# Expert rows that carry their token number and gates: one scatter per chosen expert in a two-layer perceiver kernel

### What is the reference?

```python
def _L1_ffn_ref(x, gate_w, bias, W1, W3, W2, sw1, sw3, sw2):
    D = 256; I = 128; E = 32; K = 4; T = 2 * 512
    C = 2 * T * K // E
    X = x.reshape(-1, D)
    logits = (X @ gate_w.T).astype(jnp.float32)
    scores = jax.nn.sigmoid(logits)
    _, idx = jax.lax.top_k(scores + bias[None, :], K)
    w = jnp.take_along_axis(scores, idx, axis=-1)
    w = w / jnp.clip(jnp.sum(w, axis=-1, keepdims=True), 1e-12, None)
    eid = idx.reshape(-1)
    onehot = (eid[:, None] == jnp.arange(E)[None, :]).astype(jnp.int32)
    pos = jnp.take_along_axis(jnp.cumsum(onehot, axis=0) - 1, eid[:, None], axis=1)[:, 0]
    valid = pos < C
    posc = jnp.minimum(pos, C - 1)
    Xrep = jnp.repeat(X, K, axis=0)
    xe = jnp.zeros((E, C, D), x.dtype).at[eid, posc].add(jnp.where(valid[:, None], Xrep, 0))
    h = jax.nn.silu(jnp.einsum('ecd,edi->eci', xe, W1)) * jnp.einsum('ecd,edi->eci', xe, W3)
    ye = jnp.einsum('eci,eid->ecd', h, W2)
    gflat = jnp.where(valid, w.reshape(-1), 0)
    yrows = ye[eid, posc] * gflat[:, None]
    out = yrows.reshape(-1, K, D).sum(axis=1)
    return out + jax.nn.silu(X @ sw1.T) * (X @ sw3.T) @ sw2.T

x = x + _L0_xattn_ref(...); x = x + _L0_attn_ref(...); x = x + _L0_ffn_ref(...)
x = x + _L1_xattn_ref(...); x = x + _L1_attn_ref(...)
x = x + _L1_ffn_ref(_layernorm(x, axis=-1), ...)
```

### What was edited?

An expert row now has 289 elements in place of 256: the normalized token, its number (int32 bits) and all its 32 gates. The table `places`, its scatters, its four loads and the arithmetic of its entries go. An expert's result is scaled with column D + 1 + e of its rows, and the add takes its destinations from column D. Unused places hold the number of a spare row and gates of zero. The experts' rows get six buffers in place of two, the results four in place of two; a row buffer is free once the add of its expert has landed.

```diff
 UNITS = 8
 QUADS = UNITS // 2
 ADDERS = 2
+ROW = D + 1 + E
+ROW_BUFFERS = 6
+OUT_BUFFERS = 4
 
 class Tile:
...
 ALIBI_ATTN = NORM + ["qkv_ps", ("qkv", 5), "spread", "scores_ps", "alibi", "max"] + SOFTMAX
 ROUTE = (NORM + ["up_ps", ("exp", 2), ("plus1", 2), ("inverse", 2), ("scores", 2), ("top", 2), "index", "index_f",
                  ("hot", 4), ("chosen", 2), "weight", "total", "guarded", "over_total", "gates", "pos_ps",
-                 ("hot_pos", 2), "pos", ("limits", 5), ("places", 3), "put"])
+                 ("hot_pos", 2), "pos", ("limits", 4), ("places", 2), "put"])
 
 def listed(text):
...
             return nc.dram_tensor(name, shape, dt, kind="Internal").ap()
 
-        expert_in = scratch("expert_in", (E * CAP, D))
-        places = scratch("places", (E * CAP, 2), I32)
+        expert_in = scratch("expert_in", (E * CAP, ROW))
         out_odd = scratch("out_odd", (TILES * P + CAP, D))
 
...
 
         xc = sb("xc", [P, 2, D])
         xnC, xnTC = sb("xnC", [P, D]), sb("xnTC", [P, DC, P])
-        xnM = sb("xnM", [P, 2, D])
+        xnM = sb("xnM", [P, 2, ROW])
         stC = sb("stC", [P, 16])
         vC = sb("vC", [P, PAIRS, 2 * HD + 1])
         qTC = sb("kTC", [P, DC, P])
...
         seen = sb("seen", [P, E], BF16)
         rt = sb("rt", [P, 8, TOPK])
         token = const("token", [P, 1], a["c_token"])
-        row_meta = sb("row_meta", [P, 2, TOPK, 2], I32)
         put = sb("put", [P, 2, TOPK], I32)
         part = sb("part", [P, 2, D])
 
...
         scattered = [sem(f"scattered{n}") for n in range(2)]
 
         late = Area(raw)
-        ex_x, ex_y = late.cut(2, KC, D), late.cut(2, KC, D)
         ex_xT, ex_h = late.cut(2, DC, CAP), late.cut(2, 2, CAP)
         late = Area(cx[:].rearrange("p u k d -> p (u k d)"))
         ex_w13, ex_w2 = late.cut(2, DC, 2 * EI, dt=BF16), late.cut(2, D, dt=BF16)
-        ex_meta = late.cut(E * KC, 2, dt=I32)
+        late_rows = [Area(w[:].rearrange("p c n -> p (c n)")) for w in (wq, wkT)]
+        ex_x = [late_rows[n // 3].cut(KC, ROW) for n in range(ROW_BUFFERS)]
+        ex_y = Area(wv[:].rearrange("p c n -> p (c n)")).cut(OUT_BUFFERS, KC, D)
         late = Area(cxT[:].rearrange("p u c b k -> p (u c b k)"))
         ex_w13f, ex_w2f = late.cut(2, DC, 2 * EI), late.cut(3, D)
 
...
         alib = Chain(sem("alib"), ALIBI_ATTN)
         route = Chain(sem("route"), ROUTE)
 
-        ex_in = [sem(f"ex_in{n}") for n in range(2)]
+        ex_in = [sem(f"ex_in{n}") for n in range(ROW_BUFFERS)]
         ex_w_in = [sem(f"ex_w_in{n}") for n in range(2)]
-        ex_meta_in = sem("ex_meta_in")
         ex_weights = Signal(sem("ex_weights"), 1)
         ex_xT_ps, ex_xT_in = Signal(sem("ex_xT_ps"), 1), Signal(sem("ex_xT_in"), 1)
         ex_up_ps, ex_exp = Signal(sem("ex_up_ps"), 1), Signal(sem("ex_exp"), 1)
...
                 sp.dma_start(dst, src).then_inc(s_diag, 16)
 
-            sp.dma_start(places[:, :], a["c_places"]).then_inc(s_tables, 16)
             sp.dma_start(a["out"][TILES * P:, :], a["c_zero_rows"]).then_inc(s_tables, 16)
 
             def load(t):
...
                     load_weights(Tile(1))
                 if 1 <= t.c <= 2:
                     for n in range(E // 2 * (t.c - 1), E // 2 * t.c):
-                        sp.dma_start(expert_in[bass.ts(n, CAP), :], a["c_zero_rows"]).then_inc(s_zero, 16)
+                        sp.dma_start(expert_in[bass.ts(n, CAP), :], a["c_empty_rows"]).then_inc(s_zero, 16)
                 if 3 <= t.c <= 4:
                     for n in range(9 * (t.c - 3), min(9 * (t.c - 2), TILES * P // CAP + 1)):
                         sp.dma_start(out_odd[bass.ts(n, CAP), :], a["c_zero_rows"]).then_inc(s_tables, 16)
...
 
             for p in range(2):
-                sp.wait_ge(scattered[p], 16 * 2 * TOPK * (TILES // 2))
+                sp.wait_ge(scattered[p], 16 * TOPK * (TILES // 2))
 
             def load_rows(e):
-                p = e.par
-                if e.back(2).exists:
-                    sp.wait_ge(ex_xT_ps.sem, ex_xT_ps.at(e.back(2), 0))
-                sp.dma_start(ex_x[:, p], expert_in[bass.ts(e.c, CAP), :].rearrange("(k p) d -> p k d", p=P)
-                             ).then_inc(ex_in[p], 16)
-
-            def load_meta(n):
-                rows = 8 * KC
-                sp.dma_start(ex_meta[:, n * rows:(n + 1) * rows, :],
-                             places[bass.ts(n, rows * P), :].rearrange("(g p) t -> p g t", p=P)).then_inc(ex_meta_in, 16)
+                n = e.c % ROW_BUFFERS
+                if e.back(ROW_BUFFERS).exists:
+                    old = e.back(ROW_BUFFERS)
+                    sp.wait_ge(ex_added[old.c % ADDERS], added(old))
+                sp.dma_start(ex_x[n], expert_in[bass.ts(e.c, CAP), :].rearrange("(k p) d -> p k d", p=P)
+                             ).then_inc(ex_in[n], 16)
 
             load_rows(Tile(0))
             load_rows(Tile(1))
-            for n in range(E // 8):
-                load_meta(n)
             for c in range(2, E):
                 load_rows(Tile(c))
                 load_weights(Tile(c))
...
 
             def expert_turn(e):
                 p = e.par
-                pe.wait_ge(ex_in[p], e.loads())
+                pe.wait_ge(ex_in[e.c % ROW_BUFFERS], 16 * (e.c // ROW_BUFFERS + 1))
                 for c in range(DC):
                     for k in range(KC):
                         ins = pe.transpose(psB[:, p, (2 * c + k) * P:(2 * c + k + 1) * P],
-                                           ex_x[:, p, k, c * P:(c + 1) * P], ident[:])
+                                           ex_x[e.c % ROW_BUFFERS][:, k, c * P:(c + 1) * P], ident[:])
                 ins.then_inc(ex_xT_ps.sem, 1)
 
             def expert_up(e):
...
 
             def expert_down(e):
                 p = e.par
-                if e.c == 0:
-                    act.wait_ge(ex_meta_in, 16 * (E // 8))
                 act.wait_ge(ex_down_ps.sem, ex_down_ps.at(e, 0))
-                if e.back(2).exists:
-                    act.wait_ge(ex_added[e.c % ADDERS], added(e.back(2)))
+                if e.back(OUT_BUFFERS).exists:
+                    act.wait_ge(ex_added[e.c % ADDERS], added(e.back(OUT_BUFFERS)))
                 for k in range(KC):
-                    ins = act.activation(ex_y[:, p, k, :], psC[:, p, k * D:(k + 1) * D], ACT.Copy,
-                                         scale=ex_meta[:, e.c * KC + k, 1:2].bitcast(F32))
+                    ins = act.activation(ex_y[:, e.c % OUT_BUFFERS, k, :], psC[:, p, k * D:(k + 1) * D], ACT.Copy,
+                                         scale=ex_x[e.c % ROW_BUFFERS][:, k, D + 1 + e.c:D + 2 + e.c])
                 ins.then_inc(ex_rows.sem, 1)
 
             skewed(act, (expert_turn, 0), (expert_up, 1), (expert_down, 2))
...
 
                 if t.c == 0:
                     pool.wait_ge(s_zero, 16 * E)
-                    pool.wait_ge(s_tables, 32)
                 pool.wait_ge(route.sem, route.at(t, "put"))
                 pool.reg_add(bound, below_last, 1)
                 for k in range(TOPK):
-                    for table, src in ((expert_in, xnM[:, t.par, :]), (places, row_meta[:, t.par, k, :])):
-                        pool.indirect_dma_start(
-                            out=table, out_offset=bass.IndirectOffsetOnAxis(ap=put[:, t.par, k:k + 1].bitcast(U32), axis=0),
-                            in_=src, in_offset=None, bounds_check=bound, oob_is_err=False,
-                        ).then_inc(scattered[t.par], 16)
+                    pool.indirect_dma_start(
+                        out=expert_in, out_offset=bass.IndirectOffsetOnAxis(ap=put[:, t.par, k:k + 1].bitcast(U32), axis=0),
+                        in_=xnM[:, t.par, :], in_offset=None, bounds_check=bound, oob_is_err=False,
+                    ).then_inc(scattered[t.par], 16)
 
             run(pool, GPSIMD_ORDER, {k: v for k, v in locals().items() if k in STAGE_NAMES})
 
...
                 pool.wait_ge(out_part[p], 16 * (TILES // 2))
 
             for p in range(2):
-                pool.wait_ge(scattered[p], 16 * 2 * TOPK * (TILES // 2))
-
-            pool.wait_ge(s_tables, 16 * (2 + TILES * P // CAP + 1))
+                pool.wait_ge(scattered[p], 16 * TOPK * (TILES // 2))
+
+            pool.wait_ge(s_tables, 16 * (1 + TILES * P // CAP + 1))
             pool.reg_add(bound, below_spare, 1)
 
             def expert_add(e):
 
-                p = e.par
-                if e.c == 0:
-                    pool.wait_ge(ex_meta_in, 16 * (E // 8))
                 pool.wait_ge(ex_rows.sem, ex_rows.at(e, 0))
                 if e.back(ADDERS).exists:
                     pool.wait_ge(ex_added[e.c % ADDERS], added(e.back(ADDERS)))
                 for k in range(KC):
                     pool.indirect_dma_start(
                         out=a["out"] if e.c % ADDERS == 0 else out_odd,
-                        out_offset=bass.IndirectOffsetOnAxis(ap=ex_meta[:, e.c * KC + k, 0:1].bitcast(U32), axis=0),
```

(16 more changed lines are left out.)

### Where does the old version spend its time?

The page is one execution under the profiler, slowest core; times in us unless marked ns, Lnnn a source line. Parts: engine busy times, 40 slices in busy tenths (PEclk is TensorE's granted clock), DMA queues, the critical chain, the costliest instruction groups (busy, mean ns, idle before and its releaser), DMA issues.

```text
span 3079.4 us, 59935 instructions
## 1 busy us (share of the span) xinstructions
PE 2832.5 (92%) x23400; PEld 2286.4 (74%) x23432; DVE 1983.4 (64%) x5751; ACT 1798.0 (58%) x4740; POOL 672.7 (22%) x748
## 2 busy tenths in 40 slices
PE   6899999999999999999999999999999999965482
PEld 5677888778887878787787878787878878744362
DVE  3446676666666666766666666676666666663494
ACT  3466666666666666666666666666666666632131
POOL 0011222222211222222221112222222211122273
PEclk9999999999999999999999999999999999986696
DMA  7201211111110111111111101111111110010398
GB/s 234 88 20 64 68 42 42 39 37 38 34 37 9 35 37 37 37 37 37 36 36 33 35 5 36 36 36 36 36 36 36 36 32 20 5 37 8 55 186 222
DMA packets 162443, 151.56 MB, mean 49 GB/s; under 512 B 46537, under 2 KB 156295, under 8 KB 161360
## 3 DMA queue, kind: packets, MB, share of 16 engines
q1 hardware_dynamic: 141552, 131.34, 13.9%
q0 software_dynamic: 19456, 12.19, 2.8%
q10 hardware_dynamic: 1152, 4.19, 0.3%
HBM read 127.10 MB, written 46.86 MB: 56 GB/s over the span
## 4 chain that ended last, share of the span: by engine, by line
PE 81%; DVE 9%; DMA 4%; POOL 2%; issue 2%; ACT 2%; SPq 0%; POOLq 0%; ACTq 0%
PE psS L631 21%; PE psW L631 19%; PE psC L631 12%; PE psD L631 9%; PE psB L631 8%; PE psW L714 4%; PE psD L880 3%; DVE topf L1659 2%; DMA out_odd<-qk,cx 1%; PE psC L768 1%; PE psC L648 1%; PE psB L648 1%; PE psB L768 1%; DVE hot L1662 1%; DMA cxT<-out_odd 1%
## 5 line engine op out<-in xcount | busy, mean ns | idle before, releaser
L631 PE MATMUL psW<-prTA,cx 128*128 128x256 f32 x2048 | 500.3, 387 | 25.0 <-ACT prTA L995 25.0
L631 PE MATMUL psS<-cxT,qk 128*128 128x256 f32 x2048 | 491.1, 383 | 1.8 <-ACT prA L1023 1.8
L631 PEld LDWEIGHTS psW<-prTA,cx 128*128 128x128 f32 x2048 | 370.3, 190 | 96.8 <-ACT prTA L995 40.1
L631 PEld LDWEIGHTS psS<-cxT,qk 128*128 128x128 f32 x2048 | 368.8, 190 | 47.4 <-ACT prA L1023 2.2
L1221 POOL TENSOR_TENSOR stB<-stB,neg_half 128x1 f32<-128x1 f32 x128 | 71.0, 555 | 1254.4 <-DVE stB L1349 1058.7
L1379 DVE TENSOR_REDUCE smA<-psS 128x2 f32<-128x512 f32 x256 | 176.6, 690 | 194.2 <-PE psS L631 192.9
L1023 ACT ACTIVATE prA<-psS,smA 128x256 f32<-128x256 f32 x512 | 237.1, 469 | 92.4 <-DVE smA L1379 81.2
L1123 ACT ACTIVATE prD<-prD,smD 128x256 f32<-128x256 f32 x512 | 252.8, 498 | 11.6 <-DVE smD L1565 11.6
L1565 DVE CUSTOM_DVE_ANT_0 prD<-psD,mask_add 128x256 f32<-128x256 f32 x512 | 193.9, 417 | 57.6 <-issue 57.5
L1030 ACT ACTIVATE prA<-prA,smA 128x256 f32<-128x256 f32 x512 | 230.4, 501 | 0.9 <-DVE smA L1384 0.9
L995 ACT ACTIVATE qk<-psW 128x512 f32<-128x512 f32 x256 | 152.9, 597 | 132.3 <-PE psW L631 130.0
(11 more groups left out here) (266 smaller groups left out, 6143.7 us busy)
## 6 DMA issues: line engine op xcount, KB each, us to landing
cx<-in_ctx SPq DMA_DIRECT2D x32, 512.0 KB
cxT<-in_ctxT SPq DMA_DIRECT2D x64, 256.0 KB
cxD<-in_ctx SPq DMA_DIRECT2D x32, 512.0 KB
cxTD<-in_ctxT SPq DMA_DIRECT2D x64, 256.0 KB
expert_in<-in_c_zero_rows SPq DMA_DIRECT2D x32, 256.0 KB, 6.6
mask<-in_mask SPq DMA_DIRECT2D x64, 128.0 KB, 2.7
qk<-expert_in SPq DMA_DIRECT2D x32, 256.0 KB, 4.1
cx<-in_L_ffn_W SPq DMA_DIRECT2D x96, 64.0 KB
```

What stands on the lines that cost most here:

```text
L631: return pe.matmul(out, lhsT, rhs, start=first, stop=last, **kw)
```

### How fast was the old version?

| what | value |
|---|---|
| median of 3 runs | 3083.8 us (3079.86, 3083.8, 10787.05) |
| the profiled execution's own time | 3081.21 us |
| its span | 3079.4 us, mean granted clock 0.97 |
| PE busy | 2832.5 us (92%) |
| DVE / ACT / POOL busy | 1983.4 / 1798.0 / 672.7 us |

### Faster or slower?

New time over old: 0.993, so faster.

| what | before | after |
|---|---|---|
| median of 5 runs | 3080.68 us | 3059.37 us (3055.34 to 3062.32) |
| ratio, 95% interval | 1 | 0.993, 0.9914 to 0.9945 |
| span of the profiled execution | 3079.4 us | 3057.7 us |
| PE busy | 2832.5 us | 2834.1 us |
| POOL busy | 672.7 us | 549.2 us |

A forecast was written before the change was run, and what follows sets the result against it. TensorE was taken to bound the kernel while the tiles run, GpSimd to set the experts' pace. Gains of 2 + 15 + 1 + 1 + 4 = 23 us gave 3060 us, range 3045 to 3080.

The forecast's parts named there:

- The steady part: While the tiles run: 124.8 us of GpSimd freed by 128 fewer scatters, little on the path, 2 us gained.
- The drain: Last four tiles: four scatters fewer give 5.2 us each, perhaps half for the first two, about 15 us.
- the vector operations: Per tile: two or three small vector operations fewer give 1 us more.
- half hidden: In the drain, for the two tiles before the last two, perhaps half of the 5.2 us counts.
- The start of the experts: 4.86 us of issues for the table's loads go, mostly covered by the first expert's arithmetic: 1 us gained.
- The experts: GpSimd's adds set the pace; less eviction waiting, against rows 13% longer, gives 4 us gained, net.
- Four result buffers take away the eviction's wait, at most 6 us.: In the experts: the eviction's wait for a result buffer goes with four buffers, at most 6 us.
- this wait hardly binds: In the experts: an add lands in 5.05 us, and the wait for the expert two before leaves about 5.5.
- The rival: In the experts: DMA engines limit and 1156-byte rows cost double, 45 us lost, about 3109 us; no separate chance given.

The follow-up runs named there:

- 122.8 in another run with the same experts: The kernel before, with the next tile's normalization root moved ahead of a tile's eight scatters in GpSimd's order: 3295.08 us, ratio 1.0689.
- 125.0 in another run: The changed kernel, with a second scatter of two elements put back behind each of the 128 row scatters: 3082.94 us, ratio to before 1.0008.

### Why was the prediction right, and which of its steps were not?

The forecast of 3060 us, 23 us gained, met the measured 3059.37 us, and its main cause is the right one. But two of its terms missed, in opposite directions, and that the sum fits within a microsecond is luck.

**Main cause.** The kernel is 21.3 us faster because GpSimd issues four scatters instead of eight for each of the last four tiles. With a second, small scatter put back behind each scatter of a row the kernel took 3082.94 us, a ratio of 1.0008 (0.9999 to 1.0018) to the kernel before, and the experts' first row load came 20.7 us later than in the changed kernel. In the chain of waits GpSimd stands with all eight scatters of each of these tiles. Behind them stands the root for the next tile's normalization, and behind the last tile's the experts' first row load.

**The steady part: hardly any gain.** Right, and even the 2 us counted for it did not come. The first scatter of the fourth tile from the end comes at 2697.16 us before and at 2697.66 after, though GpSimd is busy 82 instead of 105 us in 500. TensorE bounds that part, busy 493.7 of 500 us, and behind the fewer scatters GpSimd waits 3.08 us for VectorE.

**The drain: 5.2 us for each of the last two tiles, half of that for the two before.** The mechanism was right, the size too small: 16 us with the vector operations, 22.7 measured. The step that failed is "half hidden". The two tiles held to be half hidden brought 6.8 and 6.2 us, the next-to-last and last stretch 4.7 and 5.1. Putting the scatters back alone returned 6.7, 4.9, 4.8 and 5.1 us. The chain of waits in the trace of before had gone through all eight scatters in both of those tiles, with the next tile's root on GpSimd directly behind; nothing in it spoke for a half. Even in full, two tiles at 5.2 us make 10.4, while the scatters alone brought 11.5 there; the 1.1 us between are not explained. What remains over the scatters, 1.3 us of the 22.7, is about what was forecast for the fewer vector operations (1 us). But it lies wholly in one stretch, 63.62 us before and 62.30 with the scatters put back, where fewer operations in every tile should show in all four; so this term is not confirmed, and no run isolates it.

**The start of the experts: 1 us.** From the first row load to the first add it was 14.48 and is 14.38 us. The four loads of the table, 4.86 us of issues, were almost hidden behind the first expert's arithmetic. The third expert's rows were issued behind them and TensorE waited 1.65 us for these, but the first expert's last product began only 0.4 us after VectorE had its input ready (2909.97 and 2909.54 us).

**The experts: 4 us gained.** Wrong in sign: from the first add to the last it took 123.4 us (122.8 in another run with the same experts) and takes 126.5 (125.0 in another run). Two steps failed:

- "Four result buffers take away the eviction's wait, at most 6 us." They did take it away, but alone, in the kernel before, they moved the adds only from 123.4 to 122.2 us and the time by nothing that could be measured (ratio 0.9998, 0.9988 to 1.0008). GpSimd then waits for the landing of the add two experts before, 5.7 us in all. The prediction had said that this wait hardly binds, since one landing of 5.05 us stood against 5.5 us of room; in the changed kernel landings of 5.6, 5.9 and 6.3 us are found in its chain, and GpSimd waits for landed adds for 11.0 us in all, against 0.6 before.
- The six row buffers were not costed at all. A buffer that is free only when the add has landed, instead of when TensorE has turned the rows, lets the load go out just as that add lands. In the changed kernel TensorE waited 21 times for rows, 17 us in all. With nine buffers in place of six the waits for rows are gone but for the first, those of GpSimd for landed adds fall from 11.0 to 4.6 us, and the adds take 122.0 us. So the late release of only six buffers costs 3.0 to 4.5 us of this stage. In the whole time that is 0.15% at most, and the medians alone (3057.28 and 3059.37 us) don't show it clear of noise.

**The rival: longer rows at busy DMA engines, a row of 1156 bytes twice as dear, about 45 us lost.** It did not happen. A row load landed in a median of 3.9 us with 289 elements and 4.1 us with 256. With nine row buffers, the rows of 289 elements give a stage of 122.0 us. With four result buffers in the kernel before, those of 256 give 122.2.

The misses made up for one another: the drain gave 6.7 us more than forecast, and the end of the kernel 2.5 that nobody had forecast, while the experts gave 7.2 less, the steady part 2.5 less and the start of the experts 0.9 less. The 2.5 us, from the last add to the end (43.3 and 40.7 us), are not explained: the other runs, with either kind of experts, have 41.5 to 42.4 there, and the change doesn't touch it. The forecast also started from 3083.8 us for the kernel before, the median of its first three runs; all five gave 3080.68.

Where the 122.0 us with nine buffers come from can be added up. From the first issue to the last there are 63 steps of 1.54 us and a gap of 0.30, which makes 115.9 us. Waits for landed adds put 3.2 us on top of the ordinary gaps, other gaps that ran longer 2.1, and adds that ran longer 0.9. And GpSimd is not alone near its limit there: in a stretch of 20 us VectorE was busy 19.45 us. What stays open is why an add needs 4 to 6 us to land, and what spreading the adds over more outputs would change, which was not tried; with VectorE that busy, little seems left to win by it, but this is argued and not shown.

### What carries over to other kernels?

An engine that is busy for a fifth of the time can still set the end where a software pipeline drains: read each stretch of the drain by itself, and where the chain runs through a queue of instructions with the next stage's work behind it, count every instruction taken out in full (here 16 scatters of 0.975 us and their gaps of 0.30, 20.4 us, of 21.3 gained). Payloads that go to the same place belong in one indirect transfer: a second scatter of 8 bytes a row cost GpSimd 975 ns, and 132 bytes more in the first cost it 7. When a buffer's release is moved from "read" to "written back", count how far ahead the load then still goes. More buffers can mean less lead: with two row buffers, free once read, TensorE waited only for the first loads, and with six, free once the add had landed, 21 times more.

### What did the runs show of the hardware that was not expected?

- An indirect scatter of 128 rows costs GpSimd 975 ns with 8 bytes a row, 1035 with 1024 and 1042 with 1156; an indirect add of 1024 bytes costs 1540. A row length of 1156 bytes, no multiple of 512 or of 64, had no price that could be measured: a load of 256 such rows landed in a median of 3.9 us, one of rows of 1024 bytes in 4.1.
- A DMA busy share of 0.98 to 1.00 did not mark a limit in bytes: the kernel before moved 186 GB/s at 1.00, the changed one with nine row buffers 208 at 1.06 (the last three figures of the line are the clock, the DMA share and GB/s; VectorE's 19.45 us is the third busy time). What the share counts beyond the bytes no run shows.

```profile
2925.00:2945.00 20.00, 18.54 (x92) 14.77 (x92) 19.45 (x33) 9.62 (x23) 15.76 (x11) 1.00 1.06 208
```
